# Attention's high halves made by ScalarE, and its shares applied while later tiles run

### Which function is being tuned?

```python
def _L2_attn_ref(q):
    L = q.shape[1]
    scale = 1.0 / np.sqrt(HIDDEN_SIZE).astype(np.float32)
    sim = jnp.einsum('blh,bmh->blm', q, q) * scale
    sim = jnp.where(jnp.eye(L, dtype=bool)[None, :, :], jnp.float32(-1000000000.0), sim)
    attn = jax.nn.softmax(sim, axis=-1)
    return jnp.einsum('blm,bmh->blh', attn, q)

t = _to_tokens(x)
t = t + _L2_attn_ref(_ln_t(t))
t = t + _L2_ffn_ref(_ln_t(t), L2_ffn_gate_w, L2_ffn_gate_b, L2_ffn_weight1, L2_ffn_weight2)
```

### What was edited?

In the attention ScalarE makes the high half of each weight tile, right after its exponential; the low half stays with VectorE. The two terms of GpSimd's pair sum are joined on GpSimd before the column matmuls, which halves these. The mask of a diagonal block is a matmul over its own 128 columns in place of all 512. Totals and shares are computed tile by tile. For tiles 0 to 5 the share is stored to DRAM, loaded back into all partitions, multiplied into `raw` by VectorE and added to the residual by GpSimd, at fixed lags behind the tile's last step; only tiles 6 and 7 go through `Attended` in the norm. For the space of this, 10 quads of expert weights in place of 11 are held during the attention; the eleventh is loaded with the others after the norm.

```diff
--- before.py
+++ after.py
@@ -204,6 +204,7 @@
 
 
     BLOCKS = TILE // CH
+    LATE = 2
 
     def __init__(self, nc, const, raw, share):
...
-    def make_diag(self, dve, t):
-        wide = [CH, self.BLOCKS, CH]
-        self.nc.vector.tensor_tensor(self.diag_of(t), self.const.ident[:].unsqueeze(1).to_broadcast(wide),
+    def tile(self, n):
+        return NT - self.LATE + n
+
+    def diag_of(self, n):
+
+        return self.turned[:, self.BLOCKS * self.tile(n):self.BLOCKS * (self.tile(n) + 1), :]
+
+    def make_diag(self, dve, n):
+        wide, t = [CH, self.BLOCKS, CH], self.tile(n)
...
+    def wait_added(self, pe, t):
+        if t >= NT - self.LATE:
+            pe.wait_ge(self.attended, t - (NT - self.LATE) + 1)
 
 
 def build_layer_norm(nc, const, name, affine=None, src=None, project=None, keep=None, load=None, fill=None, before=None,
...
@@ -289,9 +298,9 @@
                 if mid is not None:
                     follow.pool(pool)
                 if arrive is not None:
-                    for t in range(NT):
-                        arrive.add(pool, t)
-                    pool.wait_ge(arrive.attended, NT)
+                    for n in range(arrive.LATE):
+                        arrive.add(pool, n)
+                    pool.wait_ge(arrive.attended, arrive.LATE)
 
             @block.tensor
...
@@ -305,7 +314,7 @@
                     else:
                         rhs = const.x[:, chunk(t)]
                     if arrive is not None:
-                        pe.wait_ge(arrive.attended, t + 1)
+                        arrive.wait_added(pe, t)
                     if mid is not None and t >= NT - 2:
                         pe.wait_ge(mid.added, t + 1)
...
@@ -332,12 +341,9 @@
                     before.tensor(pe, banks)
                 if follow is not None:
                     follow.begin_tensor(pe)
-                if arrive is not None:
-                    for t in range(2):
-                        arrive.widen(pe, t)
                 for t in range(NT + FOLLOW_LAG):
-                    if arrive is not None and t + 2 < NT:
-                        arrive.widen(pe, t + 2)
+                    if arrive is not None and 1 <= t <= arrive.LATE:
+                        arrive.widen(pe, t - 1)
                     if t < NT:
                         centre(t)
                     if 1 <= t <= NT:
@@ -420,16 +426,11 @@
                 if follow is not None:
                     follow.begin_vector(dve)
                 if arrive is not None:
-                    for t in range(2):
-                        arrive.make_diag(dve, t)
-                    for t in range(2):
-                        arrive.scale(dve, t)
-                        arrive.make_diag(dve, t + 2)
+                    for n in range(arrive.LATE):
+                        arrive.make_diag(dve, n)
+                    for n in range(arrive.LATE):
+                        arrive.scale(dve, n)
                 for t in range(NT + FOLLOW_LAG):
-                    if arrive is not None and t + 2 < NT:
-                        arrive.scale(dve, t + 2)
-                        if t + 4 < NT:
-                            arrive.make_diag(dve, t + 4)
                     if affine is not None and t < NT:
                         enter(t)
...
@@ -1665,6 +1665,8 @@
     SCORES, AHEAD = 4, 3
     SLOTS, SPLITS, TURNED = 4, 5, 3
     ITEM_LAG, ADD_LAG, EVICT_LAG, COLUMN_LAG, TAKE_LAG = 4, 2, 3, 4, 6
+    STORE_LAG, SPREAD_LAG, SCALE_LAG = 8, 10, 13
+    ARRIVING = TPB - Attended.LATE
 
     def last(i):
...
         score_ps = [part.ps(f"score_ps{k}", [CH, TILE]) for k in range(SCORES)]
         out_ps = [part.ps(f"out_ps{k}", [CH, TILE]) for k in range(2)]
         mirror_ps = [part.ps(f"mirror_ps{k}", [CH, TILE]) for k in range(2)]
         strip, never, below = masks.strip, masks.never, masks.below
-        (scores_done, exp_done, w_split, w_done, values_done, mirror_done, mirror_added, evicted, cleared, below_added,
+        (scores_done, exp_done, w_split, w_done, values_done, mirror_done, mirror_added, evicted, cleared, below_added, below_joined,
          column_done, column_taken, total_done, share_done) = part.sems(
-            "scores_done exp_done w_split w_done values_done mirror_done mirror_added evicted cleared below_added "
+            "scores_done exp_done w_split w_done values_done mirror_done mirror_added evicted cleared below_added below_joined "
             "column_done column_taken total_done share_done")
         turned = [part.sem(f"turned{k}") for k in range(SPLITS)]
+        share_stored, scaled, attended = part.sems("share_stored scaled attended")
+        share_spread = [part.sem(f"share_spread{k}") for k in range(2)]
 
         with nc.Block() as block:
...
@@ -1732,8 +1737,8 @@
                                                 start=False, stop=not at_diagonal)
                     if at_diagonal:
 
-                        last_one = nc.tensor.matmul(score_ps[g % SCORES][:], never[:],
-                                                    strip[:, bass.ds(DIAG - m % BLOCKS * CH, TILE)], start=False, stop=True)
+                        last_one = nc.tensor.matmul(score_ps[g % SCORES][:, chunk(m % BLOCKS, CH)], never[:], strip[:],
+                                                    start=False, stop=True)
                     last_one.then_inc(scores_done, 1)
 
...
@@ -1770,12 +1775,11 @@
 
                 def column(i):
 
-                    pe.wait_ge(below_added, sums_to(last(i)))
+                    pe.wait_ge(below_joined, i + 1)
                     pe.wait_ge(evicted, i + 1)
                     for k in range(BLOCKS):
-                        for h in range(2):
-                            last_one = nc.tensor.matmul(out_ps[i % 2][:, k:k + 1], below_sum[:, h, chunk(k, CH)],
-                                                        const.mean[:, 0:1], start=(h == 0), stop=(h == 1))
+                        last_one = nc.tensor.matmul(out_ps[i % 2][:, k:k + 1], below_sum[:, 0, chunk(k, CH)],
+                                                    const.mean[:, 0:1], start=True, stop=True)
                     last_one.then_inc(column_done, 1)
 
...
@@ -1803,18 +1807,30 @@
                     nc.scalar.activation(weight[:, g % SLOTS, :], score_ps[g % SCORES][:], ACT.Exp,
                                          bias=below[:, 0:1], scale=1.0 / math.sqrt(CH), accum_out=row_sum[:, i, m:m + 1]
                                          ).then_inc(exp_done, 1)
+                    if g >= SPLITS:
+                        act.wait_ge(values_done, g - SPLITS + 1)
+                        if is_far(g - SPLITS):
+                            act.wait_ge(turned[g % SPLITS], turns(g - SPLITS))
+                    act.wait_ge(exp_done, g + 1)
+                    nc.scalar.activation(split[:, g % SPLITS, 0, :], weight[:, g % SLOTS, :], ACT.Copy).then_inc(w_split, 1)
                     if g % 8 == 0 and g // 8 < weights.EARLY:
                         weights.load(act, g // 8)
+                    for i in range(ARRIVING):
+                        if g == last(i) + STORE_LAG:
+                            act.wait_ge(share_done, i + 1)
+                            with nc.allow_non_contiguous_dma("a column for each block"):
+                                act.dma_start(share_dram[i, :].rearrange("(k p) -> p k", p=CH), share[:, chunk(i, BLOCKS)]
+                                              ).then_inc(share_stored, 16)
+                        if g == last(i) + SPREAD_LAG:
+                            act.wait_ge(share_stored, 16 * (i + 1))
+                            if i >= 2:
+                                act.wait_ge(scaled, i - 1)
+                            act.dma_start(share_wide[:, i % 2, :], share_dram[i:i + 1, :].to_broadcast([CH, TILE])
+                                          ).then_inc(share_spread[i % 2], 16)
 
             @block.vector
             def _(dve):
                 def split_weight(g):
-                    dve.wait_ge(exp_done, g + 1)
-                    if g >= SPLITS:
-                        dve.wait_ge(values_done, g - SPLITS + 1)
-                        if is_far(g - SPLITS):
-                            dve.wait_ge(turned[g % SPLITS], turns(g - SPLITS))
-                    nc.vector.tensor_copy(split[:, g % SPLITS, 0, :], weight[:, g % SLOTS, :]).then_inc(w_split, 1)
                     dve.wait_ge(w_split, g + 1)
                     nc.vector.tensor_tensor(split[:, g % SPLITS, 1, :], weight[:, g % SLOTS, :],
...
@@ -1844,16 +1860,22 @@
                     nc.vector.tensor_scalar(row_sum[:, TPB, chunk(i, BLOCKS)], out_ps[i % 2][:, 0:BLOCKS], float(CH), None,
                                             ALU.mult).then_inc(column_taken, 1)
 
-                def total_up():
-
-
-                    dve.wait_ge(exp_done, STEPS)
-                    dve.wait_ge(column_taken, TPB - 1)
```

(88 more changed lines are left out.)

### Where does the old version spend its time?

One profiled execution on the slowest core, in us unless ns is written; L12 is line 12 of the kernel. 1 busy time (PEld: TensorE's weight loads), 2 busy tenths in 40 slices (PEclk: granted clock), 3 DMA queues, 4 the chain that ended last, 5 costly groups with the idle time before them and its releaser, 6 DMA issues. The chain is left out here.

```text
span 2010.5 us, 23054 instructions; the slowest of 8 cores (1999.1 to 2010.5 us)
## 1 busy us (share of the span) xinstructions
PE 1751.4 (87%) x6782; PEld 805.6 (40%) x6782; DVE 1567.6 (78%) x1970; ACT 1149.4 (57%) x2146; POOL 1294.7 (64%) x872
## 2 busy tenths in 40 slices
PE   8888889898989898887889999988987889888778
PEld 3333333333333333333333344433554555555344
DVE  4899999999999999985789989876015777777341
ACT  4667767676777776642253333324027989999510
POOL 1699999999999999975944544322101666666310
PEclk9899999999999999998889999998997989999889
DMA  3444444444444444410048876432743224232064
GB/s 83 146 163 164 157 164 168 169 166 150 161 156 169 169 169 169 169 63 1 0 88 168 172 154 106 82 53 83 237 140 101 84 85 137 85 108 82 0 224 134
DMA packets 206091, 255.25 MB, mean 127 GB/s; under 512 B 134950, under 2 KB 161294, under 8 KB 187534
## 3 DMA queue, kind: packets, MB, share of 16 engines
q1 hardware_dynamic: 198458, 242.22, 39.7%
q10 hardware_dynamic: 7508, 11.56, 1.8%
HBM read 222.15 MB, written 2.23 MB: 112 GB/s over the span
## 5 line engine op out<-in xcount | busy, mean ns | idle before, releaser
L1172 DVE TENSOR_TENSOR_SCAN m_state<-m_fade_ps,m_carried,m_driven 128x512 f32<-128x512 f32 x512 | 620.2, 1261 | 12.1 <-ACT m_fade_ps L1077 11.5
L1254 POOL TENSOR_TENSOR m_seen<-m_state,m_c_wide 128x1024 f32<-128x1024 f32 x254 | 595.7, 2378 | 15.2 <-DVE m_state L1172 14.1
L951 PE MATMUL m_y_ps<-m_seen,k_ident 128*128 128x512 f32 x1024 | 487.5, 603 | 37.1 <-POOL m_seen L1254 37.1
L1077 ACT ACTIVATE m_fade_ps<-m_dt,m_decay 128x512 f32<-128x512 f32 x512 | 349.1, 689 | 225.7 <-DVE m_state L1172 224.7
L951 PEld LDWEIGHTS m_y_ps<-m_seen,k_ident 128*128 128x128 f32 x1024 | 186.7, 190 | 314.7 <-issue 207.7
L1160 DVE TENSOR_TENSOR m_driven<-m_dtu_ps,m_b_wide 128x1024 f32<-128x1024 f32 x192 | 229.5, 1196 | 0.9 <-DVE m_carried L1186 0.9
L1803 ACT ACTIVATE at_weight<-at_score_ps,aq_below 128x512 f32<-128x512 f32 x144 | 99.0, 687 | 204.7 <-PE at_score_ps L1731 150.6
L1220 POOL TENSOR_TENSOR m_driven<-m_dtu,m_b_wide 128x1024 f32<-128x1024 f32 x64 | 152.0, 2375 | 34.3 <-POOLq L274 34.3
L1887 POOL TENSOR_TENSOR at_below_sum<-at_below_sum,at_weight 128x1024 f32<-128x1024 f32 x49 | 121.7, 2484 | 73.3 <-ACT at_weight L1803 72.3
L1819 DVE TENSOR_TENSOR at_split<-at_weight,at_split 128x512 f16<-128x512 f32 x144 | 139.4, 968 | 4.9
L909 PE MATMUL m_pre_ps<-l_normed,m_wconv_t 128*128 128x512 f32 x240 | 123.6, 611 | 21.8 <-ACT m_u L1013 21.8
(11 more groups left out here) (511 smaller groups left out, 3467.0 us busy)
## 6 DMA issues: line engine op xcount, KB each, us to landing
m_b_wide<-rows_dram SPq DMA_DIRECT2D x64, 1024.0 KB, 7.5
m_c_wide<-rows_dram SPq DMA_DIRECT2D x64, 1024.0 KB, 5.8
f_ring<-in_L_ffn_weight SPq DMA_DIRECT2D x70, 512.0 KB, 9.6
f_ring<-in_L_ffn_weight ACTq DMA_DIRECT2D x22, 512.0 KB, 4.8
s_wide<-sf_rows SPq DMA_DIRECT2D x8, 1024.0 KB, 5.1
s_wide<-sb_rows SPq DMA_DIRECT2D x8, 1024.0 KB, 5.1
f_ring<-in_L_ffn_weight SPq DMA_DIRECT2D x32, 256.0 KB, 6.2
s_pairs<-sf_rows SPq DMA_DIRECT2D x16, 256.0 KB, 6.2
```

The costliest lines, as they stand in the source:

```text
L951: nc.tensor.matmul(y_ps[h][:], const.ident[:], seen[:, n % AHEAD, h, :], start=False, stop=(n == NS - 1)).then_inc(y_done, 1)
L1077: nc.scalar.activation(ring_bank(q, n, h)[:], dt[q % 2][:, h, :], ACT.Exp, scale=decay[:, h, n:n + 1]).then_inc(fade_done, 1)
L1172: nc.vector.tensor_tensor_scan(state[:, n % AHEAD, h, :], ring_bank(q, n, h)[:], driven[:, s % DRIVES, h, :], carried[q % 2][:, h, n:n + 1 ...
L1254: nc.gpsimd.tensor_tensor(seen[:, n % AHEAD, :, :], state[:, n % AHEAD, :, :], c_wide[g % 2][:, s % ROWS, :].unsqueeze(1).to_broadcast([CH ...
```

### How long did it take before?

| | |
|---|---|
| Time, median of 3 runs | 2028.0 us (2019.2 to 2028.91) |
| Profiled execution, own time | 2012.29 us |
| Span of its slowest core | 2010.5 us (all cores 1999.1 to 2010.5) |
| TensorE busy | 1751.4 us, 87% |
| VectorE busy | 1567.6 us, 78% |
| ScalarE busy | 1149.4 us, 57% |
| GpSimd busy | 1294.7 us, 64% |
| Attention steps, first to last exponential | 1031.2 to 1340.2 us of the span |

### What happened to the run time?

Slower: a run takes 1.6% more time than it did.

The changed kernel takes 2058.5 us (2056.2 to 2180.2, 4 runs) against 2028.5 us for the kernel before (2019.2 to 2069.7, 4 runs): a ratio of 1.016, 95% interval 1.0115 to 1.0204. It is slower by 1.6%; 1993 us had been forecast.

The account below looks back on a forecast made before the run. TensorE was busy 286.8 of the attention's 311.0 us, its idling traced to VectorE waiting on GpSimd. Attention 25 us plus norm 10 us made 35 us saved, so 1993 us, range 1974 to 2012.

Parts of the forecast that it names:

- 25 us saved in the attention: Attention stage: 14 us of TensorE idle, 5 us from the mask and 6 us from the joined sum give 25 us.
- 10 us in the norm behind it: Norm after the attention: with six tiles already in the residual, it loses its opening wait and part of the pace, 10 us.
- nothing charged for sending six tiles' shares through DRAM: Attention, tiles 0 to 5: the sum 25 + 10 = 35 us has no term for the store and spread of shares.
- its strongest rival: Attention: store and spread queue on busy DMA, ScalarE and VectorE wait; six tiles cost 48 us, 2041 us; slower 0.04.
- 14 of its 24 us of idle time: Attention: relieving VectorE of the casts gives TensorE back about 14 us of its 24 us idle.
- the narrow mask and the joined column sum: TensorE in attention: mask on 128 columns saves 5 us over 32 matmuls; joined sum halves seven column groups, 6 us.
- The reading that VectorE's casts and subtractions wait for GpSimd's pair additions: Attention: casts average 877 ns against 0.42 us unheld, subtractions 968 ns; excess is waiting during GpSimd's 2484 ns additions.
- the shift: VectorE in attention: with the casts gone, about 70 us of the holding, a guess, moves to the subtractions.
- ScalarE's double load: Attention: ScalarE takes over 144 casts at 0.6 us each, rising from 112 to about 198 us, well under the span.

### Why was the prediction wrong?

The forecast was 1993 us: 25 us saved in the attention by relieving VectorE and trimming TensorE's work, 10 us in the norm behind it, and nothing charged for sending six tiles' shares through DRAM. The kernel came out 1.6% slower, at 2058.5 us against 2028.5 us.

**The main cause of the outcome.** The store of the shares writes 512 pieces of 4 bytes to neighbouring places in DRAM, one tile's 2 KB in all, and takes 17.5 us to land. It costs twice. ScalarE, which issues it and two steps later waits for it, stands still for 69.1 us on the profiled core. And transposes that use the same DMA engines meanwhile land late (the two beside the last store after 16.4 us), and ScalarE waits 29.0 us for transposes. The two waits together are 89 to 111 us on every core. With the four values of a partition written as one 16-byte piece, and VectorE reading them back with a stride, the store landed in 2.3 us, the two waits fell to 3.1 and 15.9 us, and the kernel took 1973.9 us against 2014.2 us: 2.0% faster than before in place of 1.6% slower. That layout alone is worth about 83 us of the stage from the first exponential to the last logit (401.0 to 317.8 us on the slowest cores), and the two waits account for 79 us of it.

**The step that failed** is the one that set the store and spread at nothing in the sum. The forecast named a landing of 8 us for each of six tiles as its strongest rival, with 2041 us, and gave slower a chance of 0.04. It took the harm for queueing of these transfers behind transposes and weights. The runs showed the reverse. The store itself is the slow one, even the last, which is issued when no weights are loaded any more, and the transposes beside it come late. Laid out otherwise, behind the same transposes and weights, it lands in some 2 us. On the profiled core the five waits for it are 13.8 us long on average (69.1 over 5), not 8. Nor was ScalarE's order the whole of it: with the spread of tiles 0 to 4 issued eight steps later, the wait for the store fell to 8.5 us, the wait for transposes rose to 81.8 us, and the kernel was still 1.1% slower than before (ratio 1.011, 95% interval 1.006 to 1.016).

**Where the forecast's relief came true, and was undersized.** Without the way through DRAM, all else of the change kept, the kernel was 1.7% faster than before (ratio 0.983, 95% interval 0.976 to 0.990), and the attention stretch took 267.5 us in place of 310. That is 42 us, where 25 had been forecast. The forecast gave TensorE back 14 of its 24 us of idle time; it got 20 (3.7 us are left), and its waits for VectorE's halves fell from 22.4 to 3.6 us. It took 11 us off TensorE's busy time for the narrow mask and the joined column sum. Those two groups did shrink by 12 us (12.9 to 7.3 us and 12.9 to 6.6 us), but busy time fell by 22 us (285.8 to 263.8); the other 10 us came with a granted clock of 0.99 where it had been 0.97, a term that the forecast did not have. No run takes the casts, the mask and the column sum apart.

**VectorE and GpSimd.** The reading that VectorE's casts and subtractions wait for GpSimd's pair additions held, and so did the shift: with the casts gone, the subtraction's mean rose from 968 to 1268 ns, 43 us more over the 144 steps where some 70 had been guessed. In the page SBUF — State Buffer the Trainium skill says in "Who interferes with whom" that VectorE and GpSimd share one port pair, which one of them holds for a whole instruction, and that a VectorE instruction with at most one SBUF input outside its two-port modes stays clear of it. The trace of the kernel before agrees: a cast that takes 0.42 us otherwise took up to 2.60 us beside GpSimd's additions of 2.4 us, while VectorE's additions that read PSUM stayed within 676 to 692 ns. One such cast:

```profile
1187.08 2.43 POOL L1887 TENSOR_TENSOR at_below_sum<-at_below_sum,at_weight 128x1024 f32<-128x1024 f32 x1 [3.97 <-ACT at_weight L1803]
1187.23 2.57 DVE L1817 CAST at_split<-at_weight 128x512 f16<-128x512 f32 x1
```

**The norm.** The 10 us forecast there came on four cores: 51.3 us from last exponential to last logit became 41.0 us on the profiled core. On the other four, where the last attention steps came sooner and the spreads landed late, it still took 49 to 50 us. With the 16-byte pieces it took 38 to 40 us on all eight. But the attention is longer with the six products, additions and spreads in it: 271 to 279 us with the 16-byte pieces against 264 to 266 us without any. Over the whole stage the two differ by less than their cores do (309 to 318 and 313 to 316 us), and the ratios (0.980 and 0.983) overlap. So even with a quick store, sending shares through DRAM was not shown to gain anything.

**ScalarE's double load** was not the trouble. With the casts on ScalarE and no store, its wait for transposes was 17.3 us and TensorE was idle for 3.7 us.

**What stays open** is why neighbouring 4-byte pieces are slow. Laid 512 bytes apart, 512 of them landed in 2.0 us; next to each other, 128 of them took 10.7 us and 512 took 17.5 us. Neighbouring 16-byte pieces landed in 2.3 us. The time is not in the store's own packets, which took 1.5% of the DMA engines' time while the last store was under way. In the page DMA: Bandwidth & Descriptors, section Specifications, the Trainium skill says that below 512 bytes the DMA engines read, modify and write. By that rule alone the pieces laid apart should have been as slow, and they were not; that writers of neighbouring words wait for each other would fit but is not shown, and at what distance it ends was not tried.

### What carries over to other kernels?

Before a small store goes onto an engine's path, look at its layout in DRAM: a column from 128 partitions becomes neighbouring 4-byte pieces, so let each partition write its values as one run and undo the order on the chip, with a stride in the instruction that reads them (here that product took 1.08 us at least in place of 0.68 us). When a DMA is slow to land, a later wait does not cure it if other transfers need the same DMA engines; hold the DMA share against GB/s, since a share that rises (0.69 to 0.95) while the bytes per second fall (133 to 115 GB/s) is the sign. And price a round trip by a run or a row of the same shape before it is set at nothing: no row of a store like this one stood behind the forecast's 8 us a tile.

### What did the runs show of the hardware that was not expected?

- The time of a small store hangs on where its pieces lie: 512 pieces of 4 bytes took 17.5 us side by side and 2.0 us at 512 bytes apart; 128 pieces took 10.7 us with 4 bytes each and 2.3 us with 16.
- Such a store slows others. The transposes' median landing went from 3.3 to 4.3 us, and to 5.0 us where the wait was moved away; the engines' share rose to 0.95 at 115 GB/s.
- The DMA profile does not put the time on the store's own packets: 528 of them took 1.5% of the engines' time in the 17 us to its landing, and the transposes' packets 117%, at 31 GB/s in all.
- TensorE's granted clock was lower where it stalled: 0.97 in the attention of the kernel before, 0.89 in the changed one and 0.99 without the store. But stalls are not the whole of it. With the pieces laid apart, cores 4 to 7 had 0.89 with TensorE idle for only 2.4 to 3.3 us of the attention, and with the 128 neighbouring 4-byte pieces the slowest core had 0.79 with 29 us of idle time. There 325.6 us of busy time stand for about the matmuls that take 264 us at 1.00; why it was so low stays open.

The timeline of the changed kernel behind its last long stall, in which TensorE had stood idle for 11.3 us, shows the two levels:

```profile
1391.47 0.38 PE L1756 MATMUL at_out_ps<-at_split,aq_v_high 128*128 128x512 f16 x1
1403.18 0.61 PE L1751 MATMUL at_out_ps<-at_split,aq_v_high 128*128 128x512 f16 x1 [11.33 <-ACT at_split L1815]
...
1405.85 0.63 PE L1769 MATMUL at_mirror_ps<-at_mirrored,aq_v_high 128*128 128x512 f16 x1
1406.27 0.63 PE L1770 MATMUL at_mirror_ps<-at_mirrored,aq_v_low 128*128 128x512 f16 x1
...
1407.91 0.38 PE L1769 MATMUL at_mirror_ps<-at_mirrored,aq_v_high 128*128 128x512 f16 x1
1408.12 0.38 PE L1770 MATMUL at_mirror_ps<-at_mirrored,aq_v_low 128*128 128x512 f16 x1
```

At 1.2 GHz the matmuls behind the stall start 0.42 us apart, and from 1407.9 on, at 2.4 GHz, 0.21 us, as before it. So part of what a stall costs comes as slower matmuls behind it.
